# Shared feed-forward moved from the feed stage to the merge stage of an adaLN block with routed experts

**Profile.** The page is one execution under the profiler, slowest core; times in us unless marked ns, Lnnn a source line. Parts: engine busy times, 40 slices in busy tenths (PEclk is TensorE's granted clock), DMA queues, the critical chain, the costliest instruction groups (busy, mean ns, idle before and its releaser), DMA issues. The chain is left out here.

```text
span 1695.5 us, 36682 instructions
## 1 busy us (share of the span) xinstructions
PE 1353.1 (80%) x9782; PEld 897.9 (53%) x9783; DVE 1319.7 (78%) x4457; ACT 746.6 (44%) x1720; POOL 552.2 (33%) x540
## 2 busy tenths in 40 slices
PE   3999969999999999999999737888888937766400
PEld 1566636666666666666666425566555624444200
DVE  5677749999999999999999754888888734434278
ACT  0344425556555655565555402333333325555300
POOL 4455410000000000000000034555556535777756
PEclk8999979999999999999999958898999868899855
DMA  8965453334333343333333267333333123333286
GB/s 257 235 196 182 145 164 94 90 90 118 99 89 90 93 123 89 90 93 99 88 91 93 63 153 202 125 116 110 107 108 118 37 87 95 107 101 101 70 240 205
DMA packets 166037, 205.85 MB, mean 121 GB/s; under 512 B 22224, under 2 KB 125872, under 8 KB 165872
## 3 DMA queue, kind: packets, MB, share of 16 engines
q1 hardware_dynamic: 116048, 147.31, 32.2%
q10 hardware_dynamic: 38384, 36.53, 7.0%
q0 software_dynamic: 11568, 21.58, 4.4%
HBM read 129.17 MB, written 81.18 MB: 124 GB/s over the span
## 5 line engine op out<-in xcount | busy, mean ns | idle before, releaser
L778 ACT ACTIVATE att_prob<-att_t 128x512 f32<-128x512 f32 (+3 forms) x1024 | 401.5, 438 | 317.2 <-PE att_t L709 313.6
L647 DVE CUSTOM_DVE_ANT_0 att_scaled<-att_s,att_table 128x512 f32<-128x512 f32 (+3 forms) x1024 | 477.6, 501 | 16.7 <-PE att_s L693 16.7
L706 PE MATMUL att_t<-ident,att_shifted 128*128 128x128 f32 x2560 | 419.3, 278 | 15.2 <-DVE att_shifted L658 14.6
L658 DVE TENSOR_SCALAR att_shifted<-att_scaled,att_top 128x512 f32<-128x512 f32 (+3 forms) x1024 | 368.5, 398 | 0.0
L706 PEld LDWEIGHTS att_t<-ident,att_shifted 128*128 128x128 f32 x2560 | 296.8, 141 | 77.3 <-issue 34.4
L693 PE MATMUL att_s<-att_K,att_Q 96*128 96x512 bf16 (+3 forms) x1024 | 247.8, 304 | 14.5 <-DMA att_K<-k_d 14.5
L620 POOL COPY att_V<-V_all 128x256 f32 (+1 forms) x64 | 25.6, 401 | 698.5 <-PE att_o L722 698.5
L709 PE MATMUL att_t<-att_future,att_identb 128*128 128x128 bf16 x1024 | 224.2, 219 | 0.0
L722 PE MATMUL att_o<-att_prob,att_V 128*32 128x512 f32 (+3 forms) x2048 | 190.3, 444 | 1.3 <-ACT att_ctxT L756 1.3
L1444 POOL DMA_INDIRECT routed_d<-exp_y,exp_ids x156 | 153.4, 983 | 71.7 <-issue 42.1
L1020 POOL DMA_INDIRECT region_d<-feed_rows,feed_place x128 | 124.5, 973 | 151.8 <-ACT feed_rows L1331 120.0
(11 more groups left out here) (157 smaller groups left out, 1883.4 us busy)
## 6 DMA issues: line engine op xcount, KB each, us to landing
ctx_d<-att_ctxT ACTq DMA_DIRECT2D x64, 256.0 KB, 2.0
q_d<-proj_part SPq DMA_DIRECT2D x32, 384.0 KB, 2.5
k_d<-proj_part SPq DMA_DIRECT2D x32, 384.0 KB, 2.6
att_Q<-q_d SPq DMA_DIRECT2D x64, 192.0 KB, 3.0
att_K<-k_d SPq DMA_DIRECT2D x64, 192.0 KB, 3.5
exp_rows<-region_d ACTq DMA_DIRECT2D x39, 258.0 KB, 2.9
x<-in_x SPq DMA_DIRECT2D x16, 512.0 KB, 4.1
att_Q<-q_d SPq DMA_DIRECT2D x64, 128.0 KB, 3.0
```

What stands on the lines that cost most here:

```text
L647: last = nc.vector.tensor_tensor_reduce(scaled[:, r, c:c + w], s_ps[r][:, c:c + w], table[:, g, h, N - w:N], 1.0, 0.0, ALU.mult, ALU.max, ...
L658: last = nc.vector.tensor_scalar(shifted[:, r, c:c + w], scaled[:, r, c:c + w], 0.0, top[:, r, i:i + 1], ALU.max, ALU.subtract)
L706: last = nc.tensor.matmul(t_ps[u % 2][:, c:c + P], shifted[:, u % SLOTS, c:c + P], ident[:, :], start=True, stop=c not in diagonal, is_tra ...
L778: nc.scalar.activation(out, src, ACT.Exp).then_inc(exped, 1)
```

**Timings so far.**

| what | value |
|---|---|
| time, median of 3 runs (range) | 1698.38 us (1697.83 to 1700.84) |
| profiled execution: its own time, its span | 1697.22 us, 1695.5 us |
| busy over the span: TensorE, VectorE, ScalarE, GpSimd | 1353.1, 1319.7, 746.6, 552.2 us |
| feed, 1180 to 1340 us of the span (160 us): TensorE, VectorE, ScalarE, GpSimd busy; granted clock | 134.93, 130.80, 59.14, 91.71 us; 0.92 |
| experts, 1400 to 1600 us (200 us): the same | 138.99, 78.47, 107.19, 146.25 us; 0.95 |
| merge, 1640 to 1696 us (56 us): the same | 0.00, 48.85, 0.00, 35.49 us; 0.50 |
| transposes of the experts' rows on TensorE (exp_tp) | 25.8 us |

**Task.**

```python
h = _layernorm(x) * (1 + ca) + sa
x = x + ga * attention(h)                       # ... @ Wo + bo
h = _layernorm(x) * (1 + cb) + sb
# feed-forward of h, token by token
scores = sigmoid(h @ gate_w.T)
_, sel = top_k(scores + expert_bias, 2)         # two of eight experts
routed = sum over the two of  relu((h * score) @ w_up[e].T)**2 @ w_down[e].T     # bf16
shared = relu(h @ shared_w_up.T)**2 @ shared_w_down.T                            # f32, hidden width 352
x = x + gb * (routed + shared)
```

**Patch.**

- `feed`: the shared expert is gone, and so is the gating of it. `Wog` is made on VectorE; `gabo` is computed once in `prepare` and enters the output product as a matmul with a row of ones, so `xb` is gone. Centring, scaling and shifting become two passes of `scalar_tensor_tensor` (the root no longer stands before the first). The turned rows `hT` are stored to DRAM. Each engine's step handles parts of several batches (normalise and `Wog` three batches ahead, sends one behind), with two sets of accumulators for the output product.
- `experts`: a tile's result is stored by one plain DMA in tile order. Each row's place is turned into its slot in that order by a few VectorE operations at the start. Token numbers no longer travel with the rows.
- `merge`: loads `hT` and the shared weights, computes the shared expert on TensorE and ScalarE; GpSimd gathers each token's two rows by indirect DMA, eight for a batch; VectorE adds the two, the shared result, gates, and adds `X_all`.

In the diff, what `merge` had before and the changed loads of `feed` are left out.

```diff
                 after(nc.vector.tensor_scalar(gsgn[:, :, :], g[:, :, :], 0.0, 2.0, ALU.is_ge, ALU.mult), own)
                 after(nc.vector.tensor_scalar(gsg2[:, :, :], gsgn[:, :, :], 1.0, None, ALU.subtract), own)
                 nc.vector.tensor_tensor(gate[:, :, :], gmag[:, :, :], gsg2[:, :, :], ALU.mult).then_inc(gate_done, 1)
+                dve.wait_ge(gate_done, 3)
+                nc.vector.tensor_tensor(gabo[:, :], gate[:, 0, :], bo[:, :], ALU.mult).then_inc(gate_done, 1)
 
 
...
         def steps(eng, step):
 
-            step(0, 0, False, True, True)
-            step(1, 1, True, True, True)
-            pairs(eng, 2, B - 2, lambda b, s: step(b, s, True, True, True))
-            step(B - 2, 0, True, True, False)
-            step(B - 1, 1, True, False, False)
+            for b in range(-1, 3):
+                step(b, b % 2)
+            pairs(eng, 3, B - 5, step)
+            for b in range(B - 5, B):
+                step(b, b % 2)
+
+        def within(b):
+
+            return not isinstance(b, int) or 0 <= b < B
 
         with nc.Block() as block:
 
...
+                def gated_out(b, s):
+                    dve.wait_ge(ga_in[s], (b // 2 + 1) * 32)
+                    if later(b, 2):
+
+                        dve.wait_ge(S["ao_done"], (b - 1) * 2)
+                    nc.vector.tensor_tensor(Wog[:, s, :, :], Wo[:, :, :],
+                                            ga[:, s, :].unsqueeze(1).to_broadcast([P, KD, D]), ALU.mult
+                                            ).then_inc(S["wog_done"], 1)
+
                 def residual(b, s):
-                    dve.wait_ge(S["xb_done"], b + 1)
+                    dve.wait_ge(x_in[s], (b // 2 + 1) * 16)
                     for m in range(2):
                         dve.wait_ge(S["ao_done"], b * 2 + (m + 1))
-                        nc.vector.tensor_tensor(X_all[:, bass.ds(b * T + 2 * m, 2), :], ao[m][:, :, :],
-                                                xb[:, s, 2 * m:2 * m + 2, :], ALU.add).then_inc(S["x1"], 1)
+                        nc.vector.tensor_tensor(X_all[:, bass.ds(b * T + 2 * m, 2), :], ao[s][m][:, :, :],
+                                                x[:, s, 2 * m:2 * m + 2, :], ALU.add).then_inc(S["x1"], 1)
                     hold(dve, S["x1"], b * 2 + 2)
                     for t in range(T):
                         nc.vector.bn_stats(stats[:, s, t, :], X_all[:, b * T + t, :]).then_inc(S["stats"], 1)
...
                 def modulate(b, s):
+                    dve.wait_ge(ld2[s], (b // 2 + 1) * 16)
+                    if later(b, 1):
+                        dve.wait_ge(S["h"], b * T)
+                    for t in range(T):
+                        nc.vector.scalar_tensor_tensor(out=xm[:, t, :], in0=X_all[:, b * T + t, :],
+                                                       scalar=mv[:, s, t, 0:1], in1=mod2[:, s, 0, :],
+                                                       op0=ALU.subtract, op1=ALU.mult).then_inc(S["centred"], 1)
                     dve.wait_ge(S["rstd"], b + 1)
-                    if later(b, 1):
-                        dve.wait_ge(S["xm"], b)
+                    hold(dve, S["centred"], b * T + T)
+                    if later(b, 2):
+
+                        dve.wait_ge(S["rows"], (b - 1) * (2 * T))
                     for t in range(T):
-                        nc.vector.tensor_scalar(xn[:, t, :], X_all[:, b * T + t, :], mv[:, s, t, 0:1],
-                                                rstd[:, s, t:t + 1], ALU.subtract, ALU.mult).then_inc(S["xn"], 1)
-                    dve.wait_ge(ld2[s], (b // 2 + 1) * 16)
-                    dve.wait_ge(S["xn"], b * T + T)
-                    if later(b, 1):
-                        dve.wait_ge(S["h"], b)
-                    nc.vector.tensor_tensor(xm[:, :, :], xn[:, :, :], mod2[:, s, 0, :].unsqueeze(1).to_broadcast(
-                        [P, T, D]), ALU.mult).then_inc(S["xm"], 1)
-                    dve.wait_ge(S["xm"], b + 1)
-                    if later(b, 2):
-
-                        dve.wait_ge(S["rows"], (b - 1) * (2 * T))
-                    nc.vector.tensor_tensor(h[:, s, :, :], xm[:, :, :], mod2[:, s, 1, :].unsqueeze(1).to_broadcast(
-                        [P, T, D]), ALU.add).then_inc(S["h"], 1)
+                        nc.vector.scalar_tensor_tensor(out=h[:, s, t, :], in0=xm[:, t, :],
+                                                       scalar=rstd[:, s, t:t + 1], in1=mod2[:, s, 1, :],
+                                                       op0=ALU.mult, op1=ALU.add).then_inc(S["h"], 1)
 
                 def route(b, s):
 
...
-                def finish(b, s):
-
-                    dve.wait_ge(S["shared"], b * 2 + 2)
-                    nc.vector.tensor_tensor(X_all[:, bass.ds(b * T, T), :], X_all[:, bass.ds(b * T, T), :],
-                                            shared[:, :, :], ALU.add).then_inc(S["x1s"], 1)
+                    nc.vector.tensor_copy(keep["place"][:, bass.ds(b * (2 * T), 2 * T)],
+                                          posf[:, :, :].rearrange("p c t -> p (c t)")).then_inc(S["own"], 1)
...
-                def step(b, s, prev, nxt, nxt2):
-                    if prev:
-                        gate(b - 1, 1 - s)
-                    if nxt:
+                dve.wait_ge(S["w_in2"], 32)
+
+                def step(b, s):
+                    if within(b + 1):
                         residual(b + 1, 1 - s)
-                    route(b, s)
-                    if nxt:
+                    if within(b):
+                        route(b, s)
+                    if within(b + 1):
                         modulate(b + 1, 1 - s)
-                    if nxt2:
-                        normalise(b + 2, s)
-                    locate(b, s)
-                    if prev:
-                        finish(b - 1, 1 - s)
+                    if within(b + 3):
+                        normalise(b + 3, 1 - s)
+                        gated_out(b + 3, 1 - s)
+                    if within(b):
+                        locate(b, s)
                 steps(dve, step)
-                gate(B - 1, 1)
-                finish(B - 1, 1)
                 dve.wait_ge(S["own"], B * CHAIN)
...
                 def attention_out(b, s):
                     pe.wait_ge(S["ct"], b + 1)
                     pe.wait_ge(S["wog_done"], b + 1)
+                    pe.wait_ge(ga_in[s], (b // 2 + 1) * 32)
                     for m in range(2):
-                        if m and later(b, 2):
-
-                            pe.wait_ge(S["shared"], (b - 1) * 2)
+                        if later(b, 2):
+
+                            pe.wait_ge(S["x1"], (b - 2) * 2 + (m + 1))
+                        nc.tensor.matmul(ao[s][m][:, :, :], one[:, :],
+                                         gabo[:, s, :].unsqueeze(1).to_broadcast([1, 2, D]), start=True, stop=False)
                         for t2 in range(2):
                             t = 2 * m + t2
                             for k in range(KD):
-                                last = nc.tensor.matmul(ao[m][:, t2, :], CT[:, s, k, t * P:(t + 1) * P],
-                                                        Wog[:, s, k, :], start=(k == 0), stop=(k == KD - 1))
+                                last = nc.tensor.matmul(ao[s][m][:, t2, :], CT[:, s, k, t * P:(t + 1) * P],
+                                                        Wog[:, s, k, :], start=False, stop=(t2 == 1 and k == KD - 1))
                         last.then_inc(S["ao_done"], 1)
 
                 def turn(b, s):
 
-                    pe.wait_ge(S["h"], b + 1)
+                    pe.wait_ge(S["h"], b * T + T)
                     for j in range(KD):
                         if later(b, 1):
...
-                def step(b, s, prev, nxt, nxt2):
-                    if nxt:
-                        attention_out(b + 1, 1 - s)
-                    router(b, s)
-                    expand(b, s)
-                    rank(b, s)
-                    contract(b, s)
-                    if nxt:
+                def step(b, s):
+                    if within(b + 1):
                         turn(b + 1, 1 - s)
+                        router(b + 1, 1 - s)
+                    if within(b + 3):
+                        attention_out(b + 3, 1 - s)
+                    if within(b + 1):
+                        rank(b + 1, 1 - s)
                 steps(pe, step)
...
+                def step(k, r, follow):
+                    hold(sp, S["y"], (k + 1) * (T // 2))
+                    sp.dma_start(dram["done"][bass.ds(k * BIG, BIG), :].rearrange("(t p) c -> p t c", p=P),
+                                 y[:, r, :, :]).then_inc(sent[r], 16)
+                steps(sp, step)
+                for r in range(RING):
+
+                    sp.wait_ge(sent[r], 16 * len(range(r, TILES, RING)))
...
-                def step(k, r, follow):
-                    for t in range(T):
-                        if t % 2 == 0:
```

(145 more changed lines are left out.)

337 lines of the change are left out of this document (137 added, 200 removed).

**Estimate beforehand.** It took three nearly equal engines to bound the feed, GpSimd's scatters the experts before, and shared matmuls beside gathers the merge after. Feed -148, experts -45 and merge +105 sum to -88 us: 1610 us, range 1575 to 1650.

**Effect.** Run time went down by 5.1%.

| | before | after |
|---|---|---|
| time, median | 1699.61 us | 1613.7 us (1609.55 to 1616.23) |
| ratio | | 0.9489, interval 0.9462 to 0.9517 |
| profiled execution: its time, its span | 1697.22, 1695.5 us | 1614.74, 1613.0 us |

A forecast was written before the change was run, and what follows sets the result against it.

The forecast's parts named there:

- The feed, predicted -148: Feed stage: 9.9 us less for each of 16 batches, 158 us, of which 10 is given back for a longer start.
- a batch at 13 us after the change: Feed: VectorE at 12 us, TensorE and GpSimd at 11 us, so close together, should give 13 us a batch.
- 0.35: Feed, VectorE: each of eight added 128x256 passes takes about 0.35 us, by the measured rate of its larger ones.
- VectorE's sum: Feed: VectorE loses passes of 10.4 of some 18.6 us a batch, gains eight passes and the Wog product: 12 us.
- the allowance above it: Feed: a batch was put at 13 us, with VectorE, the busiest engine, at 12 us.
- the engines wait in turn: Feed before, 22.9 us a batch: VectorE and TensorE are each busy over 80% of the stage, yet both wait in turn.
- the moved work, the shared matmuls' 10.9 us a batch: Moved from feed to merge, not removed; in the feed it stood in a chain that waited, in the merge it streams.
- The experts, predicted -45: Experts stage: without GpSimd's pace-setting scatters each of 39 tiles gets shorter; the slot table costs 5 us on VectorE.
- 5.8 to 4.4 us: Experts, time a tile: 5.8 us at the pace of GpSimd's scatters, 4.4 us without them.
- The merge, predicted +105: Merge: from about 83 us to some 188 us, with shared matmuls beside 128 gathers at 1.25 us (160 us), loading and last store.
- TensorE's shared matmuls, 174 us predicted: Merge: shared matmuls moved from the feed, 10.9 us for each of 16 batches, 174 us.
- The 1610 us that were predicted: Whole kernel: forecast time after a sum of -88 us, range 1575 to 1650; faster was given 0.88.

**Why the total was right and its parts were not.**

**The main cause.** The kernel went from 1699.6 to 1613.7 us because the feed lost 124 us (and the experts 64.5), more than the merge gained (105.7). In the feed the change breaks a ring that closed on GpSimd, and this is shown for about 68 of the 124 us. In the feed before, GpSimd sent a batch's eight pieces (10 us), then took the root of the next batch (1.05 us). VectorE's centring had to wait for that root and then took 5.3 us beside GpSimd's products. Scale, shift, turned rows and their copies followed, and in ScalarE's queue the scaled rows of the batch to be sent stood behind them, so that only then its sends could start: 22.9 us. With GpSimd's sends put a batch behind and the root between their halves, and nothing else, the kernel before took 1.6% less time (27 us). With GpSimd's products out of the feed it took 2.9% less (50 us), and with both 3.9% less (68 us, 17.9 us a batch), with the shared expert still in place. The rest of the feed's gain came with the remaining parts of the change, the shared expert's leaving among them.

**The feed, predicted -148, measured -124 us.** The prediction put a batch at 13 us after the change, 1 us above the busiest engine; it was 13.76 us in the steady part and 14.56 us on average. One fused pass of 128x256 took 0.48 us and not 0.35, which is 1.0 us more for the eight, but VectorE's sum still came out as predicted, 11.95 us for 12. Too small was the allowance above it: VectorE had 1.8 us of gaps in the batch read. And the first batches were slower: their three intervals took 53.5 us, where three steady ones take 41.3, among other things because VectorE waited 8.1 us once for a load of `inv`. The direction was right and the size was off. But the prediction only added up what each engine would have to do, and said of the 22.9 us before that the engines wait in turn; the ring through GpSimd, on which the gain depended, is not in it.

**What the shared matmuls cost in the feed: a wrong step.** The prediction said that the moved work, the shared matmuls' 10.9 us a batch, stood in the feed in a chain that waited. They filled TensorE's gaps. With the shared expert left out of the feed, the kernel before took 1708.9 us, 0.3% more, and a batch 22.84 us, although TensorE's busy time fell from 85 to 40 us in 100. So moving them was worth nothing until the ring was gone. After that they filled TensorE: with both GpSimd edits it was busy 95 us in 100 at the full clock and a batch took 17.9 us, more than the 13.76 us of the changed feed. How the last 4.2 us divide between the shared expert, the deeper pipelining and the fused passes was not separated.

**The experts, predicted -45, measured -64.5 us.** That the scatters on GpSimd set the pace was read rightly, though it was not tried by itself on the chip: VectorE waited 48.7 us for them before the change:

```profile
L1493 DVE COPY exp_xT<-exp_tp 128x1024 bf16<-128x1024 bf16 x39 | 26.9, 691 | 59.5 <-DMA routed_d<-exp_y,exp_ids 48.7 <-PE exp_tp L1520 10.8
```

The size was off for two reasons. A tile fell from 4.98 to 3.74 us (the 38 intervals between the first and the last transposes, before and then after), where the prediction had taken 5.8 to 4.4 us; that is -47 us. Its 5.8 us spread over the tiles one wait of 24.5 us that GpSimd had before its first scatter.

```profile
L1520 PEld LDWEIGHTS exp_tp<-exp_identb,exp_rows x312: 95/98/152, 1398.1 to 1587.5; 128*128 128x128 bf16 x156
```
```profile
L1462 PEld LDWEIGHTS exp_tp<-exp_identb,exp_rows x312: 95/98/152, 1275.0 to 1417.1; 128*128 128x128 bf16 x156
```

And after the last tile's transposes GpSimd still had a backlog of 17 scatters: 27.9 us passed until the merge began, against 10.1 after the change. The prediction left out this -18 us.

**The merge, predicted +105, measured +105.7 us.** The sum was TensorE's shared matmuls, 174 us predicted and 172 measured, with TensorE busy in 140 of 140 us. But the shared expert alone is not what the stage pays for. With it left out of the merge, 128 gathers, 1.26 us apart, still held the stage at 170.3 us, 90 us more than before the change; putting the shared expert beside them costs only 15.5 us there, or 24 us of the kernel's time by the ratios. Either of the two is long enough to make up most of the 105.7 us, and a merge with the shared expert and no gathers was not tried. Nor did scatters and gathers trade evenly: the experts gained 64.5 us without their scatters, and gathers alone give back 90 in the merge.

**Why the total fitted.** The feed missed by 24 us and the experts by 20 us the other way. The 1610 us that were predicted are close to 1613.7 us by that cancellation, and not because each term was right.

**The centring beside GpSimd.** In the kernel before, the longest centring instruction took 4.36 us and the median one 0.40 us; GpSimd's three products in the same place take 0.72 + 1.26 + 2.33 = 4.31 us. The long one is the first of the four in 13 of the 16 batches; in the batch read it starts 0.05 us after the first product and ends 0.15 us after the last. The Trainium skill, "SBUF — State Buffer", section "Who interferes with whom", says that VectorE in a two-port mode, which `tensor_scalar` can enter, and GpSimd contend for one pair of ports, and that the one that comes second is blocked for the other's whole instruction. The trace agrees in that one instruction in four waits out GpSimd's products, though three of them in a row, and with these out of the feed the four take 1.38 us and not 5.33. In which mode they ran no run here shows.

**What to carry to other kernels.**

A stage in which two engines are busy over 80% of the time can still be held by a ring that closes on a third, busy for little more than half of it (GpSimd, 91.71 of 160 us). Follow one batch from an instruction to the same instruction of the next batch, and see whether the waits close into a ring, through the order of an engine's queue as well as through data. What is not on the ring does not set the pace: here 45 of TensorE's 85 busy us in 100 were taken away, and nothing was gained. The Trainium skill, "Perfetto Trace Analysis", section "Optimization Strategy", advises to find the gaps of the engine in question and the semaphore that each waits for; here that walk goes from TensorE's turn of the rows to the centring, from there to the root, and from the root to the eight sends ahead of it in GpSimd's own queue.

**What the runs showed of the hardware that was not expected.**

- The granted TensorE clock did not follow busy time alone. It was 1.00 with 95 us in 100 busy (both GpSimd edits) and 0.64 with 40 in 100 (shared expert out), but 0.71 in the changed feed with 113 us in 120 busy. There it goes up and down with each batch: in the one read it was 1.00 during the transposes and the router's products (1124.0 to 1127.7 us) and 0.50 to 0.55 through the two pairs of bias and output products behind them (1127.7 to 1138.3). Spreading the bias over 128 rows gave 0.76, so its single row is not the main reason; what is stays open.
- A gather of 128 rows costs GpSimd as much as a scatter: about 1.26 us from start to start while nothing else holds it up, 0.94 to 0.96 us of it busy.
- VectorE's gating of 128x1024 in the merge took 1.23 us alone and 3.25 us beside GpSimd's addition in the kernel before, which itself took 3.0 us there and 2.34 us alone.
